# Last three maps of a graph network: the first map two pieces ahead, two result buffers, four places for squares, and another order of the normalization's scaling

**Profiler page.** One profiled execution on the slowest core, in us unless ns is written; L12 is line 12 of the kernel. 1 busy time (PEld: TensorE's weight loads), 2 busy tenths in 40 slices (PEclk: granted clock), 3 DMA queues, 4 the chain that ended last, 5 costly groups with the idle time before them and its releaser, 6 DMA issues.

```text
span 2251.2 us, 20350 instructions
## 1 busy us (share of the span) xinstructions
PE 2078.1 (92%) x7057; PEld 1189.2 (53%) x7057; DVE 802.9 (36%) x1525; ACT 580.4 (26%) x1078; POOL 815.2 (36%) x845
## 2 busy tenths in 40 slices
PE   6688888889999999999999999979998899999995
PEld 2355555554454444445544455537893345546674
DVE  8616666669101121000031000046502414535554
ACT  0154444442000032000051000163103433534442
POOL 0373777777756777777773000000000000000000
PEclk8889999999999999999999999989999999999997
DMA  8015556776554422454514444227950000000000
GB/s 256 10 40 199 193 182 237 268 277 240 158 148 154 144 70 85 140 156 147 158 29 113 153 145 159 73 73 244 326 189 0 1 0 5 5 10 8 7 10 16
DMA packets 108585, 271.78 MB, mean 121 GB/s; under 512 B 45759, under 2 KB 72847, under 8 KB 103108
## 3 DMA queue, kind: packets, MB, share of 16 engines
q1 hardware_dynamic: 67636, 189.66, 26.9%
q10 hardware_dynamic: 14224, 80.33, 9.3%
q0 software_dynamic: 26624, 0.48, 0.9%
HBM read 186.68 MB, written 83.70 MB: 120 GB/s over the span
## 4 chain that ended last, share of the span: by engine, by line
PE 86%; DVE 7%; issue 3%; ACT 2%; DVEq 1%; DMA 0%; SPq 0%; ACTq 0%
PE bank L1461 35%; PE bank L1543 15%; PE bank L1496 6%; PE bank L1429 6%; PE bank L1355 5%; PE bank L1531 4%; PE bank L1564 3%; PE bank L1341 3%; DVE emb L641 2%; PE bank L1263 2%; PE bank L1337 1%; PE bank L1304 1%; PE bank L1395 1%; PE bank L1411 1%; PE bank L1305 1%
## 5 line engine op out<-in xcount | busy, mean ns | idle before, releaser
L1461 PE MATMUL bank<-ring,h_nm 128*128 128x512 f32 (+2 forms) x2100 | 800.0, 539 | 4.1 <-PE bank L1461 1.5
L1461 PEld LDWEIGHTS bank<-ring,h_nm 128*128 128x128 f32 x2100 | 394.8, 190 | 374.9 <-issue 200.6
L462 POOL DMA_INDIRECT A_d<-wS,idxA x416 | 414.3, 996 | 240.7 <-issue 125.0
L462 POOL DMA_INDIRECT C_d<-cnt,idxC x416 | 398.3, 957 | 150.3 <-issue 126.6
L1543 PE MATMUL bank<-za,w 128*128 128x512 f32 (+2 forms) x896 | 341.2, 543 | 12.2 <-ACT za L1209 12.2
L1543 PEld LDWEIGHTS bank<-za,w 128*128 128x128 f32 x896 | 171.2, 192 | 181.0 <-issue 133.9
L1355 PE MATMUL bank<-emb,hot 128*128 128x512 f32 x416 | 121.9, 415 | 41.2 <-issue 31.0
L1064 ACT ACTIVATE emb<-bank 128x512 fp32r<-128x512 f32 x208 | 113.0, 595 | 133.5 <-PE bank L1341 133.5
L1147 ACT COPY PT<-bank 128x512 f32<-128x512 f32 (+2 forms) x28 | 14.9, 531 | 512.3 <-PE bank L1461 512.3
L773 DVE BATCH_NORM_STATS2 bst<-HT 128x6 f32<-128x512 f32 (+2 forms) x42 | 26.3, 626 | 329.0 <-ACT HT L1110 329.0
L1496 PE MATMUL bank<-ring,h1hi 128*128 128x398 f32 (+1 forms) x350 | 132.7, 379 | 2.8 <-DVE S_T L901 2.3
(11 more groups left out here) (193 smaller groups left out, 1919.2 us busy)
## 6 DMA issues: line engine op xcount, KB each, us to landing
ring<-A_d SPq DMA_DIRECT2D x75, 795.0 KB, 4.4
ring<-A_d SPq DMA_DIRECT2D x75, 768.0 KB, 4.4
C_d<-zt ACTq DMA_DIRECT2D x25, 1564.0 KB, 5.5
ring<-C_d SPq DMA_DIRECT2D x25, 795.0 KB, 4.4
ring<-C_d SPq DMA_DIRECT2D x25, 768.0 KB, 4.3
chunk<-in_edge_attr SPq DMA_DIRECT2D x103, 128.0 KB
A_d<-wS,idxA POOLq DMA_INDIRECT x416
C_d<-cnt,idxC POOLq DMA_INDIRECT x416, 2.7
```

What stands on the lines that cost most here:

```text
L462: pool.indirect_dma_start(dram[:, :], bass.IndirectOffsetOnAxis(ap=idx[:, j:j + 1], axis=0), values[:, j:j + 1], None).then_inc(S[f"{name} ...
L1461: ins = pe.matmul(bank[q][:, 0:w], h_nm[:, k, m * P:m * P + P], ring[:, n_ % NSLOT, at:at + w], start=opens, stop=closes)
```

**Starting point.**

| what | value |
|---|---|
| median of 3 runs | 2254.66 us (2253.91 to 2292.14) |
| profiled execution, its own time | 2253.0 us |
| its span | 2251.2 us |
| TensorE busy over the span | 2078.1 us (92%) |
| VectorE, ScalarE busy over the span | 802.9 us (36%), 580.4 us (26%) |
| mean granted TensorE clock | 0.969 |
| first map of a 512-column piece on TensorE | 13.90 us |
| second map of a 512-column piece on TensorE | 55.10 us |
| the last three maps in the span | from 1682.33 us to the end |

**Computes.**

```python
def _L1_gnn_ref(x, edge_index, edge_attr, eps, ...):        # n = 3125, H = 1024
    ...                                                     # edge embedding and segment sum
    h = (1.0 + eps) * x + agg
    h = jax.nn.relu(_ln(h @ w1 + b1, g1, be1))              # 256 -> 1024
    h = jax.nn.relu(_ln(h @ w2 + b2, g2, be2))              # 1024 -> 1024
    y = h @ w3 + b3                                         # 1024 -> 256
    out = x + y
    out = _ln(out, bn_g, bn_b)
    return jax.nn.relu(out)
# _ln: (x - mean) * rsqrt(var + eps) * g + b over the features of one node
```

**Change tried.** The first map runs two pieces ahead of the second, into two `za` buffers; the squares have four places instead of two; `sq`, `rstd` and `acc` lie in other memory. VectorE and ScalarE finish the first map's normalization of piece p+1 while TensorE makes the first map of piece p+2. On VectorE, `take_result` (which empties a bank of the third map) now stands behind `scale_rows(1, p)`. TensorE may begin the first map as soon as its bank is empty. After the last piece the results are taken and finished in turns.

```diff
+SEQ = [(0, 0), (0, 1)]
+for _p in range(NM):
+    SEQ += [(1, _p)] + [(0, _p + 2)] * (_p + 2 < NM)
+POS = {u: n for n, u in enumerate(SEQ)}
+SQ = 4
...
+        za = [put(f"za{i}", [P, KH, 512], (ht_at, h_at)[i]) for i in range(2)]
...
 # VectorE
-            for p in range(NM + 2):
-                if p < NM:
-                    scale_rows(0, p)
-                if 2 <= p:
-                    for b in MB[p - 2][2:]:
-                        take_result(b)
-                if 1 <= p <= NM:
-                    scale_rows(1, p - 1)
+            for oc in range(KH // 2):
+                add_squares(0, 1, oc)
+            scale_rows(0, 0)
+            for oc in range(KH // 2, KH):
+                add_squares(0, 1, oc)
+            for p in range(NM):
                 for oc in range(KH):
-                    if p < NM:
-                        add_squares(1, p, oc)
+                    add_squares(1, p, oc)
                     if oc % 2 and 2 <= p and oc // 2 < len(MB[p - 2]):
                         finish_result(MB[p - 2][oc // 2])
                 if p + 1 < NM:
+                    scale_rows(0, p + 1)
+                if p + 2 < NM:
                     for oc in range(KH):
-                        add_squares(0, p + 1, oc)
-                if 1 <= p <= NM:
-                    for b in MB[p - 1][:2]:
+                        add_squares(0, p + 2, oc)
+                elif p:
+                    take_result(MB[p - 1][0])
+                scale_rows(1, p)
+                if p:
+                    for b in MB[p - 1][p + 2 >= NM:]:
                         take_result(b)
+            for b in MB[NM - 2]:
+                finish_result(b)
+            for b in MB[NM - 1][:2]:
+                take_result(b)
+            for n_, b in enumerate(MB[NM - 1]):
+                finish_result(b)
+                if n_ + 2 < len(MB[NM - 1]):
+                    take_result(MB[NM - 1][n_ + 2])
...
 # ScalarE
-                if oc >= 2:
-                    act.wait_ge(S["m_acc"], 7 * (2 * p + s) + oc - 1)
-                elif p or s:
-                    act.wait_ge(S["m_acc"], 7 * (2 * p + s))
+                if oc >= SQ:
+                    act.wait_ge(S["m_acc"], 7 * u + max(oc - SQ, 1))
+                elif u:
+                    act.wait_ge(S["m_acc"], 7 * (u - 1) + 4 + oc)
...
+            for p in range(NM):
                 for oc in range(KH):
-                    if p < NM:
-                        take_features(1, p, oc)
+                    take_features(1, p, oc)
                     if oc % 2 and 2 <= p and oc // 2 < len(MB[p - 2]):
                         result_deviation(MB[p - 2][oc // 2])
                 if p + 1 < NM:
-                    for oc in range(KH):
-                        take_features(0, p + 1, oc)
-                if p < NM:
-                    row_deviation(1, p)
+                    row_deviation(0, p + 1)
+                if p + 2 < NM:
+                    for oc in range(KH // 2):
+                        take_features(0, p + 2, oc)
                 if p + 1 < NM:
-                    row_deviation(0, p + 1)
+                    apply_rows(0, p + 1)
+                if p + 2 < NM:
+                    for oc in range(KH // 2, KH):
+                        take_features(0, p + 2, oc)
+                row_deviation(1, p)
+                apply_rows(1, p)
+            for b in [*MB[NM - 2], *MB[NM - 1]]:
+                result_deviation(b)
...
 # TensorE
+                    if p < 2 and oc < CB:
+                        pe.wait_ge(S["c_ev"], OUTS if p else DH * NG0 + oc + 1)
...
-            first_map(0)
+            pe.wait_ge(S["w_cen"], DH + KH)
+            first_map(0, range(KH))
+            first_map(1, range(KH // 2))
             mean_squares(0, 0)
+            first_map(1, range(KH // 2, KH))
...
-            for p in range(NM + 1):
-                if p < NM:
-                    second_map(p)
-                if p + 1 < NM:
-                    first_map(p + 1)
-                if p < NM:
-                    mean_squares(1, p)
-                if p:
-                    for b in MB[p - 1][:2]:
-                        third_map(b, p - 1)
+            for p in range(NM):
+                second_map(p)
                 if p + 1 < NM:
                     mean_squares(0, p + 1)
+                if p + 2 < NM:
+                    first_map(p + 2, range(KH))
+                elif p:
+                    third_map(MB[p - 1][0], p - 1)
+                mean_squares(1, p)
                 if p:
-                    for b in MB[p - 1][2:]:
+                    for b in MB[p - 1][p + 2 >= NM:]:
                         third_map(b, p - 1)
+            for b in MB[NM - 1]:
+                third_map(b, NM - 1)
```

More of the change, by code:

```diff
@@ L93 @@
 CB = 5
+SEQ = [(0, 0), (0, 1)]
[3 more added lines that the diff above has]
+SQ = 4
+MSEQ = [(0, 0)]
+for _p in range(NM):
+    MSEQ += [(0, _p + 1)] * (_p + 1 < NM) + [(1, _p)]
 def build(nc, t, out):
@@ L156, in build @@
         assert 8192 + 2 * GT * 2 * D * 4 <= DH * LDA * 4 + 576
-        za = put("za", [P, KH, 512], ht_at)
+        za = [put(f"za{i}", [P, KH, 512], (ht_at, h_at)[i]) for i in range(2)]
         zb = [put(f"zb{i}", [P, KH, 512], ht_at + 16384 * (i + 1)) for i in range(2)]
@@ L161, in build @@
         h1b = put("h1b", [P, 2, D], ht_at + 53248)
-        rstd = [put("rstd0", [P, 512], ht_at + 55296), put("rstd1", [P, 512], h_at)]
-        sq = put("sq", [P, 2, 512], h_at + 2048)
-        acc = [put(f"acc{i}", [P, 512], h_at + 6144 + 2048 * i) for i in range(2)]
+        acc = [put(f"acc{i}", [P, 512], h_at + 16384 + 2048 * i) for i in range(2)]
         tblC = put("tblC", [NR, RE], ht_at)
@@ L208, in build @@
         w1 = put("w1", [P, DH, HID], wt_at)
+        sq = put("sq", [P, SQ, 512], wt_at + 8192)
         tb_at = region(11264)
@@ L226, in build @@
         t1t = put("t1t", [P, 2, D], hg_at + 4096)
+        rstd = [put(f"rstd{i}", [P, 512], hg_at + 2048 * i) for i in range(2)]
         relT = own("relT", [P, GT, NGR])
@@ L921, in add_squares @@
                     return
-                dve.wait_ge(S["m_sq"], 16 * p + 8 * s + oc + 1)
-                n_ = 7 * (2 * p + s) + oc - 1
+                u = POS[s, p]
+                dve.wait_ge(S["m_sq"], 8 * u + oc + 1)
                 if oc == 1:
@@ L928, in add_squares @@
                 else:
-                    dve.wait_ge(S["m_acc"], n_)
-                    dve.tensor_tensor(acc[s][:, 0:w], acc[s][:, 0:w], sq[:, oc % 2, 0:w], ALU.add
+                    dve.wait_ge(S["m_acc"], 7 * u + oc - 1)
+                    dve.tensor_tensor(acc[s][:, 0:w], acc[s][:, 0:w], sq[:, oc % SQ, 0:w], ALU.add
                                       ).then_inc(S["m_acc"], 1)
@@ L934, in scale_rows @@
                 w = MP[p][1]
-                z = za if s == 0 else zb[p % 2]
+                z = (za, zb)[s][p % 2]
                 rc = ("m_rc1", "m_rc2")[s]
@@ L1183, in take_features @@
             def take_features(s, p, oc):
-                n_ = 16 * p + 8 * s + oc
+                u = POS[s, p]
+                n_ = 8 * u + oc
                 w = MP[p][1]
-                z = za if s == 0 else zb[p % 2]
+                z = (za, zb)[s][p % 2]
                 act.wait_ge(S["m_ch"], n_ + 1)
                 act.activation(z[:, oc, 0:w], bank[n_ % CB][:, 0:w], ACT.Identity, bias=mb[:, s, oc:oc + 1])
-                if oc >= 2:
-                    act.wait_ge(S["m_acc"], 7 * (2 * p + s) + oc - 1)
-                elif p or s:
-                    act.wait_ge(S["m_acc"], 7 * (2 * p + s))
-                act.activation(sq[:, oc % 2, 0:w], bank[n_ % CB][:, 0:w], ACT.Square, bias=mb[:, s, oc:oc + 1]
+                if oc >= SQ:
+                    act.wait_ge(S["m_acc"], 7 * u + max(oc - SQ, 1))
+                elif u:
+                    act.wait_ge(S["m_acc"], 7 * (u - 1) + 4 + oc)
+                act.activation(sq[:, oc % SQ, 0:w], bank[n_ % CB][:, 0:w], ACT.Square, bias=mb[:, s, oc:oc + 1]
                                ).then_inc(S["m_sq"], 1)
@@ L1220, in result_deviation @@
                 act.activation(ysd[:, :], ymv[:, 1:2], ACT.Sqrt, bias=epsc[:, 0:1]).then_inc(S["m_sdy"], 1)
-            act.wait_ge(S["c_ev"], OUTS)
+            act.wait_ge(S["b_done"], NB)
             act.wait_ge(S["b_cen"], 2)
@@ L1225, in _ @@
                 take_features(0, 0, oc)
+            for oc in range(KH // 2):
+                take_features(0, 1, oc)
             row_deviation(0, 0)
-            for p in range(NM + 2):
-                if p < NM:
-                    apply_rows(0, p)
-                if 1 <= p <= NM:
-                    apply_rows(1, p - 1)
+            for oc in range(KH // 2, KH):
+                take_features(0, 1, oc)
+            apply_rows(0, 0)
+            for p in range(NM):
                 for oc in range(KH):
-                    if p < NM:
-                        take_features(1, p, oc)
+                    take_features(1, p, oc)
```

(43 more changed lines are left out.)

**After the run.** Change in run time: +0.58%.

The changed kernel takes 2266.5 us (median of 5 runs, 2265.67 to 2306.24) against 2254.66 us before: a ratio of 1.0058, 95% interval 1.004 to 1.0076. It is slower by 0.6%, some 12 us. Some executions of every kernel, the profiled ones of the changed kernel and of two experiments among them, are some 40 us longer, and in these three profiles the granted clock in the first 300 us is 0.77 against 0.91 before, so the ratios leave such executions out and all traces are compared inside the stage only, whose three maps do the same work.

A forecast was written before the change was run, and what follows sets the result against it. TensorE was taken to bound the stage. 23 us lost to waits and lower clock (45 instead of 22), less 12 us won in the tail, made it 11 us slower: 2265 us, range 2244 to 2278.

The forecast's parts named there:

- the old waits: TensorE's waits before the last second map ends, some 22 us with lower clock: nearly all go, some 2 us stay.
- The new waits, 6.5, 9.7, 8, 7.6 and 3 us: TensorE stalls before the third map's third block until VectorE takes the first result: 6.5, 9.7, 8, 7.6 and 3 us.
- The finished result, 3.4 us: From the third piece on, a finished result on VectorE also stands ahead of the take: 3.4 us.
- The clock behind the waits, some 8 us: Lower clock on TensorE, some 8 us lost on top of the stalls for taken results.
- the loss ahead of the end: Stalls and lower clock on TensorE before the tail: 45 us lost instead of 22, so 23 us more.
- The end, 12 us shorter: Tail: last scaling begins about 8 us earlier, last small block runs beside a finish; about 12 us gained.
- The other side that the forecast named: ScalarE's work overlaps more than counted, VectorE reaches results in time, stalls vanish: about 2225 us; no separate chance given.

**Why the prediction was right.**

The forecast was 11 us slower, 2265 us; the kernel took 2266.5 against 2254.66 us.

**The cause.** The kernel is slower because VectorE empties the third map's banks only after it has scaled the second map's features. The third map has two banks, so its third block waits for the first one's result. With the first two results taken ahead of that scaling and nothing else altered, the kernel took 2229.89 us, 1.05% less than the kernel before and 37 us less than the changed one, and the four long waits for a taken result fell from 30.2 to 1.6 us in all.

**That the old waits would go, but for 2 us.** Right. TensorE's waits for the first norm's scaled features fell from 12.2 to 2.2 us, those for the sums of squares behind the variances from 4.8 us to none, and 1.6 us at the stage's start to 0.3.

**The new waits, 6.5, 9.7, 8, 7.6 and 3 us.** Right in place and size: 6.2, 9.3, 7.7, 7.1 and 2.6. They came from one in-order count on ScalarE and VectorE: the result was forecast to be taken 29 us after the end of the second map, and TensorE went on 28.6 us after it. The Trainium skill, PSUM — Partial Sum Buffer, section Engine vs sequencer instructions, says that the queues of ScalarE, VectorE and GpSimd are strict FIFO; the trace agrees, for the take, 0.34 us of work on a bank that was full some 9 us earlier, began only when the 4.91 us of scaling ahead of it had ended.

**The finished result, 3.4 us, as the reason why the second wait is longer.** The size came out, but the reason is wrong, and the agreement is luck there. From the second of these pieces on, VectorE normalizes and finishes a result of an earlier piece first. That did delay its next reciprocal by 3.4 us, but most of that fell into time in which ScalarE was busy anyway: ScalarE waited 1.7 us for VectorE behind it, so by my estimate the finish cost at most that. The take came no later than in the first piece (28.2 us after the second map against 28.6). The second wait is 3 us longer because TensorE's first map of a 384-column piece takes 10.48 us instead of 13.90, and it reached the wait 3.4 us sooner.

**The clock behind the waits, some 8 us.** Too small: the pairs of blocks behind the four long waits took 9.4 to 10.1 us instead of 7.07, which is 11.1 us, and the first second map lost 1.8 more: 12.9 us in all, and 5.4 before. In the 9.7 us behind the first of these waits the granted clock was 0.73, a mix of the two levels, 1.2 and 2.4 GHz (0.5 and 1); in the last 4.8 us of the second wait it was 0.50. With it the loss ahead of the end was 26 us where 23 was forecast.

**The end, 12 us shorter.** Right: 51.8 us from the last second map to the end of the span became 39.7. The reciprocal of the last scaling began 4.6 us after that map instead of 13.1, and VectorE waited 1.7 us for the last small block instead of 5.4. With the old order of VectorE put back there, in the kernel with the early takes, the time rose by 9.9 us, to 2239.77 us, so most of the gain at the end is that order.

**The rivals.** The deeper look-ahead is not what costs: it is kept in the kernel of 2229.89 us. ScalarE's order is only part of the chain: with its last four banks of the first map and the second map's root ahead of applying the first norm, the kernel took 2259.67 us (one run), and the waits for a taken result still came to 30.1 us, against 37.8 in the changed kernel. And in the kernel before, takes put behind the first map's scaling cost 51 us (2305.19 us), without any second piece of look-ahead. The other side that the forecast named, work of ScalarE that overlaps more than was counted, no stalls and about 2225 us, did not come: the stalls stood. Its time is close to what the kernel does once the takes are moved.

What isn't separated: with the takes moved, the stage up to the end of the last second map takes 506.5 us against 518.6 before. How much of these 12 us belongs to the second buffer for the first map's features, to the four places for squares, or to the early start, no run shows. No kernel had one of them alone.

**What to carry to other kernels.**

When a reordering shortens one chain, look in each in-order engine for the short steps that free something for the busiest engine, here a 0.4 us copy out of one of two banks, and count what now stands ahead of each: 8.3 us of reciprocal and scaling made that step late in four of the pieces. Count that chain from one fixed event in the trace with measured durations and hold it against the busy engine's own work from the same event; the difference is the wait. Add what the clock takes back behind it, and put the freeing step ahead of long work whose own users come later.

**What the runs showed of the hardware.**

The clock's price is set less by the length of a wait than I expected. Behind waits of 6.2 to 9.4 us the next 7.07 us of matmuls took 1.9 to 3.1 us more, with no clear order by length (9.26 us of wait cost 2.3 and 7.07 us cost 3.1 in the changed kernel; two waits of 7.47 us cost 3.0 and 1.9 in the kernel before with late takes). Behind waits of 0.7 and 0.95 us they took 0.1 us more. A wait of 2.65 us, in the same place of the program, cost 0.1 us in the changed kernel (3.72 us for a block of 3.62) and 1.8 us (5.41 us) in the kernel with early takes, in the same with the old end and in that with ScalarE's other order. In the kernel with early takes the granted clock of that block was 0.68, in the changed kernel 1.00; what stood before it differed only further back, and why it fell there stays open.
